# Four chained graph layers: the attention pass and the node stage of each attention layer become one phase

### What does this kernel compute?

```python
h = maximum(layernorm(x), 0)
for l in range(3):
    ht = einsum('nd,rdo->nro', h, W_rel[l])             # 16 products a node: a table of N*16 rows
    h_rel = segment_sum(ht[src, etype], dst) + h @ W_loop[l] + b_rel[l]
    z = (h @ W_gat[l]).reshape(n, 4, 32)
    el, er = sum(z * attn_l[l], -1), sum(z * attn_r[l], -1)
    e = leaky_relu(el[src] + er[dst], 0.2)
    ex = exp(e - segment_max(e, dst)[dst])
    h_gat = segment_sum(ex / segment_sum(ex, dst)[dst] * z[src], dst).reshape(n, 128) + b_gat[l]
    hc = concatenate([h_rel, h_gat], 1) @ W_fuse + b_fuse
    if l == 0:
        hc = hc * sigmoid(concatenate([hc, mean(temporal_weight)], 1) @ W_gate + b_gate)
    h = relu(hc)
x = x + h
```

### What does the change do?

`attend_pass` and `fuse_phase` become one function, `attend_layer`. `attend_plan` places the node work into the steps of the pass: a chunk of up to four tiles may begin (`den`) when the groups that can reach it are summed, one kind of chunk work is done a step (`den`, `fuse`, in the first layer `gate`, in the last `out`), and one tile a step. A tile's relation products are four matmuls of 512 columns ("quarters") at four places of a step, and one more for `z`, `el` and `er`. What is left when the groups end follows as `tail`. `g_table`, `er_table` and `ht` become two each, used in turn. `acc` is cleared at the start of each layer by VectorE and ScalarE. `x` is put into HBM in the first layer and its buffer serves as the second staging buffer until the last layer loads it again. `W_loop` is multiplied with the first half of `W_fuse` at the start of each layer (`wfold`), and the attention vectors with `W_gat` (`wz`). The sums have two PSUM banks in the place of four, the turned one-hot matrices one buffer in the place of two. ScalarE makes all copies of a tile and issues its store. The loops over steps are unrolled.

```diff
+def attend_plan(l):
+    chain_of = ["den", "fuse"] + ["gate"] * (l == 0) + ["out"] * (l == LAYERS - 1)
+    with_tiles, n_steps = l < LAYERS - 1, NG // RING
...
+    for step in range(n_steps):
+        if waiting:
+            t = waiting.pop(0)
+            tiles[step].append(t)
+            splits[step + 1].append(("split", t))
+        if pending:
+            kind, q = pending[0]
+            first = -(-(ready_after(CS[q]) - 1) // RING) + 1
+            if kind != "den" or step >= first:
+                pending.pop(0)
...
+                kinds[step].append((kind, q))
+                if kind == chain_of[-1]:
+                    waiting += tiles_of(q)
...
-        ps = ph.ps("ps", [P, RING, 4 * P])
-        ps_two = ph.ps("ps_two", [P, 2, 512])
+        ps = ph.ps("ps", [P, SUMS, 4 * P])
+        ps_turn = ph.ps("ps_turn", [P, 512])
...
-            with eng.Fori(part.first, part.stop - 1) as i:
-                step(i, 1, False, False)
-                step(i + 1, 0, False, False)
+            for st in range(part.first * 2, part.stop * 2):
+                step(st // 2, st % 2, st == part.first * 2, st == part.stop * 2 - 1)
...
+            st = [ph.sb("st", [P, R16, ROW]), n.x[:, :].rearrange("p (r c) -> p r c", c=ROW)]
...
             def _(pe):
                 def multiply(i, p, s):
-                    pe.wait_ge(added, i * 8 + (4 * p + s + 1))
+                    pe.wait_ge(added, i * 8 + (4 * p + s + 1 + RING - SUMS))
...
                 def turn_hot(i, p, s):
-                    pe.wait_ge(hot_t, i * 8 + (c + 1))
+                    pe.wait_ge(hot_t, i * 8 + (c + 2))
...
                     t.then_inc(x_turned, 1)
+                    for t in new_tiles:
+                        quarter(t, 0)
                     if not first:
                         multiply(*before(i, p), 2)
...
                     if not first:
                         multiply(*before(i, p), 3)
+                    for kind, q in now(kinds, i, p):
+                        node(kind, q)
+                    for t in new_tiles:
+                        quarter(t, 1)
                     multiply(i, p, 0)
+                    for t in new_tiles:
+                        quarter(t, 2)
                     if not final:
                         turn_hot(*after(i, p), 0)
                     multiply(i, p, 1)
                     if not final:
                         for s in range(1, RING):
                             turn_hot(*after(i, p), s)
+                    for t in new_tiles:
+                        quarter(t, 3)
+                    if not final:
                         look_up(*after(i, p))
+                    for t in new_tiles:
+                        scores_of(t)
...
+                    elif kind == "fuse":
...
+                        nc.tensor.matmul(fb[:, 2, 0:w], wfold[:, :], chunk(ht, c), start=True, stop=False)
+                        nc.tensor.matmul(fb[:, 2, 0:w], n.wfuse[:, 0, :], rel[:, 0:w], start=False, stop=False)
+                        nc.tensor.matmul(fb[:, 2, 0:w], n.wfuse[:, 1, :], rt[:, 0:w], start=False, stop=True).then_inc(fused, 1)
...
             def _(act):
+                def keep_quarter(t, u):
...
+                    if u == 0:
+                        if i == 1 and l == 0:
+                            act.wait_ge(x_moved, 16)
+                        if i >= 2:
+                            act.wait_ge(stored_row[i % 2], 16 * (i // 2))
+                    act.wait_ge(made, 5 * i + u + 1)
+                    nc.scalar.copy(st[i % 2][:, 4 * u:4 * u + 4, 0:D], fb[:, u % 2, :].rearrange("p (r o) -> p r o", o=D)).then_inc(took, 1)
+
+                def keep_scores(t):
...
+                    nc.scalar.copy(st[i % 2][:, :, D:ROW], fb[:, 0, 0:D + H].unsqueeze(1).to_broadcast([P, R16, D + H])).then_inc(rows_ready, 1)
...
+                    act.dma_start(tab, st[i % 2][0:full, :, :].rearrange("p r c -> p (r c)")).then_inc(stored_row[i % 2], 16)
...
             def _(dve):
...
+                    nodes = now(kinds, i, p) + now(splits, i, p) + now(takes, i, p)
...
+                    for kind, q in nodes:
+                        node(kind, q)
...
+                    if kind == "take":
+                        v.tensor_copy(d[:, 0:w], chunk(n.acc[:, 2, :], c)).then_inc(taken, 1)
+                    elif kind == "den":
+                        dve.wait_ge(den_made, i + 1)
+                        v.tensor_scalar(d[:, 0:w], fb[:, 2, 0:w], 1e-30, None, ALU.max).then_inc(den_read, 1)
+                        dve.wait_ge(den_read, i + 1)
+                        link(v.reciprocal(d[:, 0:w], d[:, 0:w]))
+                        link(v.tensor_copy(rel[:, 0:w], chunk(n.acc[:, 0, :], c)))
+                        v.tensor_tensor(rt[:, 0:w], chunk(n.acc[:, 1, :], c), d[:, 0:w], ALU.mult).then_inc(gat_ready, 1)
...
-def fuse_phase(nc, n, l, w_rel, table, er_table, out):
...
-            attend_pass(nc, n, l, g_table, er_table, flag_table)
-            fuse_phase(nc, n, l, a["L3_gnn_W_rel"], g_table, er_table, out)
+            attend_layer(nc, n, l, g_table[l % 2], er_table[l % 2], g_table[(l + 1) % 2], er_table[(l + 1) % 2], flag_table, x_table, w_rel, ht_turns[l % 2], ht_turns[(l + 1) % 2], out)
```

More of the change, by code:

```diff
@@ L1374, in _, with tiles_of, drain, attend_layer @@
                         sp.wait_ge(stored_row[1], 16 * (n_tiles // 2))
-                        sp.wait_ge(stored_e, 16 * (1 + n_tiles))
-def attend_pass(nc, n, l, table, er_table, flag_table):
+                        sp.wait_ge(stored_e, 16 * (2 + n_tiles))
+def attend_plan(l):
+    chain_of = ["den", "fuse"] + ["gate"] * (l == 0) + ["out"] * (l == LAYERS - 1)
+    with_tiles, n_steps = l < LAYERS - 1, NG // RING
+    def tiles_of(q):
+        return list(range(CS[q][0], CS[q][0] + CS[q][1])) if with_tiles else []
+    kinds, takes, tiles, splits = ([[] for _ in range(n_steps + 1)] for _ in range(4))
+    pending, waiting = [(kind, q) for q in range(len(CS)) for kind in chain_of], []
+    for step in range(n_steps):
[8 more added lines that the diff above has]
+                pending.pop(0)
+                if kind == "den":
+                    takes[step - 1].append(("take", q))
+                kinds[step].append((kind, q))
+                if kind == chain_of[-1]:
+                    waiting += tiles_of(q)
+    def drain(split, pending, waiting):
+        order = list(split)
+        while pending or waiting:
+            if pending:
+                kind, q = pending.pop(0)
+                order += [("take", q)] * (kind == "den") + [(kind, q)]
+                if kind == chain_of[-1]:
+                    waiting += tiles_of(q)
+            if waiting:
+                t = waiting.pop(0)
+                order += [("tile", t), ("split", t)]
+        return order
+    tail = drain(splits[n_steps], pending, waiting)
+    redo = drain([], [(kind, q) for q in range(len(CS)) for kind in chain_of], [])
+    return kinds, takes, tiles, splits, tail, redo
+def attend_layer(nc, n, l, table, er_table, table_next, er_next, flag_table, x_table, w_rel, ht, ht_next, out):
     KC, KA = 12, 2
+    gating, last = l == 0, l == LAYERS - 1
+    kinds, takes, tiles, splits, tail, redo = attend_plan(l)
+    n_steps = NG // RING
     with Phase(nc, f"att{l}") as ph:
@@ L1397, in attend_pass @@
         er_in = [ph.sem(f"er_in{k}") for k in range(2 * RING)]
-        flags_in = [ph.sem(f"flags_in{p}") for p in range(2)]
+        flags_in = ph.sem("flags_in")
         half_hot, hot_turned, hot_t = ph.sem("half_hot"), ph.sem("hot_turned"), ph.sem("hot_t")
@@ L1440, in before, with steps @@
             return (i, 0) if p else (i - 1, 1)
-        def steps(eng, part, step, finish):
-            step(part.first, 0, True, False)
-            with eng.Fori(part.first, part.stop - 1) as i:
-                step(i, 1, False, False)
-                step(i + 1, 0, False, False)
-            step(part.stop - 1, 1, False, True)
-            finish(part.stop - 1, 1)
+        def steps(part, step, finish, drain):
+            for st in range(part.first * 2, part.stop * 2):
+                step(st // 2, st % 2, st == part.first * 2, st == part.stop * 2 - 1)
+            finish(part.stop - 1, 1)
+            for kind, q in redo if part.extra else tail:
+                drain(kind, q)
@@ new lines, in attend_layer @@
+        gated, sig, h_ready = ph.sem("gated"), ph.sem("sig"), ph.sem("h_ready")
+        turned, x_new, stored = ph.sem("turned"), ph.sem("x_new"), ph.sem("stored")
+        made, took, rows_ready = ph.sem("made"), ph.sem("took"), ph.sem("rows_ready")
+        stored_row = [ph.sem(f"stored_row{k}") for k in range(2)]
+        parted_er, stored_e = ph.sem("parted_er"), ph.sem("stored_e")
+        chunk_done = h_ready if gating else hc_ready
+        d, rt, rel = (ph.sb(name, [P, 4 * P]) for name in ("d", "rt", "rel_v"))
@@ new lines, in attend_layer @@
+        gbias, fbias, wfold = ph.sb("gbias", [P, 1]), ph.sb("fbias", [P, 1]), ph.sb("wfold", [P, D])
```

(198 more changed lines are left out.)

330 lines of the change are left out of this document (85 added, 245 removed).

### Where does the old version spend its time?

One profiled execution on the slowest core, in us unless ns is written; L12 is line 12 of the kernel. 1 busy time (PEld: TensorE's weight loads), 2 busy tenths in 40 slices (PEclk: granted clock), 3 DMA queues, 4 the chain that ended last, 5 costly groups with the idle time before them and its releaser, 6 DMA issues. The chain is left out here.

```text
span 4576.0 us, 56109 instructions
## 1 busy us (share of the span) xinstructions
PE 2796.0 (61%) x15581; PEld 2158.5 (47%) x15581; DVE 2489.7 (54%) x6116; ACT 694.9 (15%) x1169; POOL 2904.4 (63%) x2994
## 2 busy tenths in 40 slices
PE   0565546656566664566627777673777767377776
PEld 0555544444344453343416666431666643166664
DVE  2333345444455552233427777584777769467777
ACT  0000000000000101111222222111222211122221
POOL 0677757777677775777727777333777733377772
PEclk9777877777788886667758888796888878688888
DMA  2222212222122221344434444264444427444441
GB/s 65 62 55 57 56 45 53 57 56 57 48 58 57 57 62 39 83 120 120 157 110 109 108 109 109 71 287 173 109 108 108 108 76 299 172 109 108 108 108 50
DMA packets 211416, 446.67 MB, mean 98 GB/s; under 512 B 110081, under 2 KB 130097, under 8 KB 201851
## 3 DMA queue, kind: packets, MB, share of 16 engines
q0 software_dynamic: 113152, 261.74, 22.7%
q1 hardware_dynamic: 90346, 180.51, 10.4%
q10 hardware_dynamic: 7728, 2.26, 0.2%
HBM read 276.10 MB, written 168.19 MB: 97 GB/s over the span
## 5 line engine op out<-in xcount | busy, mean ns | idle before, releaser
L1461 POOL DMA_INDIRECT att_g<-g_table,c_i x1248 | 1210.4, 970 | 533.9 <-issue 379.3
L647 POOL DMA_INDIRECT conv_g<-h_table,c_src x832 | 787.9, 947 | 300.0 <-issue 240.4
L680 PE MATMUL conv_sums<-conv_oh,conv_g 128*128 128x256 f32 x1664 | 566.1, 500 | 410.0 <-DMA conv_g<-h_table,c_src 382.3
L1490 PE MATMUL att_ps<-att_oh,att_g 128*128 128x128 f32 x2496 | 655.8, 351 | 22.5 <-DVE att_exd L1658 15.7
L680 PEld LDWEIGHTS conv_sums<-conv_oh,conv_g 128*128 128x128 f32 x1664 | 394.5, 248 | 578.9 <-DMA conv_g<-h_table,c_src 483.3
L1491 PE MATMUL att_ps<-att_oh,att_g 128*128 128x128 f32 x2496 | 566.5, 315 | 0.0
L647 POOL DMA_INDIRECT mean_g<-h_table,c_src x416 | 395.4, 950 | 173.6 <-issue 163.8
L1490 PEld LDWEIGHTS att_ps<-att_oh,att_g 128*128 128x128 f32 x2496 | 465.0, 232 | 73.4 <-issue 40.0
L647 POOL DMA_INDIRECT rel_g<-m_table,c_i x416 | 393.1, 945 | 163.9 <-issue 162.4
L1491 PEld LDWEIGHTS att_ps<-att_oh,att_g 128*128 128x128 f32 x2496 | 463.1, 231 | 0.0
L682 PE MATMUL mean_sums<-mean_oh,mean_g 128*128 128x128 f32 x832 | 220.0, 356 | 222.5 <-DMA mean_g<-h_table,c_src 212.0
(11 more groups left out here) (302 smaller groups left out, 4543.5 us busy)
## 6 DMA issues: line engine op xcount, KB each, us to landing
g_table<-fuse_st SPq DMA_DIRECT2D x48, 2080.0 KB, 6.5
g_table<-rel_st SPq DMA_DIRECT2D x12, 2080.0 KB
g_table<-acc SPq DMA_DIRECT2D x12, 2080.0 KB, 8.3
att_g<-g_table,c_i POOLq DMA_INDIRECT x1248, 2.8
conv_g<-h_table,c_src POOLq DMA_INDIRECT x832, 2.5
mean_g<-h_table,c_src POOLq DMA_INDIRECT x416, 2.5
rel_g<-m_table,c_i POOLq DMA_INDIRECT x416, 2.5
att_flags<-flag_table SPq DMA_DIRECT2D x78, 64.0 KB, 2.3
```

The costliest lines, as they stand in the source:

```text
L647: pool.indirect_dma_start(self.g[:, b, j, :], None, self.table, bass.IndirectOffsetOnAxis(ap=self.idx[:, t:t + 1], axis=0)).then_inc(part. ...
L680: ins = mm(self.ps[:, s, 0:2 * WIN], self.g[:, b, j, :], self.oh[:, k, j, :, :].rearrange("p a w -> p (a w)"), start=first, stop=last)
L1461: pool.indirect_dma_start(g[:, k, j, :], None, table, bass.IndirectOffsetOnAxis(ap=n.c_i16[:, t:t + 1], axis=0)).then_inc(part.got[k], 16)
L1490: nc.tensor.matmul(ps[:, s, 0:WIN], g[:, k, j, 0:D], oh[:, k, j, :], start=j == 0, stop=j == TPG - 1, skip_group_check=True)
```

### How fast was the old version?

| | before |
|---|---|
| time, median of three runs (lowest to highest) | 4575.68 us (4573.81 to 4578.93) |
| the profiled execution: own time, span | 4577.8 us, 4576.0 us |
| busy: TensorE, VectorE, ScalarE, GpSimd | 61%, 54%, 15%, 63% |
| DMA read from and written to HBM | 276.10 MB, 168.19 MB |
| gathers of the attention passes on GpSimd | 1248, 970 ns each |
| one reciprocal of a node chunk (512 columns) on VectorE, in the chain that ended last | 3.37 us |

### Faster or slower?

Change in run time: -5.5%.

| | before | after |
|---|---|---|
| time, median (lowest to highest) | 4576.56 us (4573.81 to 4578.93) | 4321.64 us (4319.67 to 4332.93) |
| the profiled execution: span | 4576.0 us | 4319.9 us |
| ratio of the mean times, 95% interval | | 0.9448 [0.9436, 0.946] |

Both medians are of four runs; the kernel before has one run more here than in the table ahead of the change. The change takes 255 us off. These lines of the profile after answer to that table: the busy time of the engines, and the gathers of the attention passes.

What follows compares the result with a forecast made beforehand. GpSimd gathers were taken to pace the attention pass at 20.3 us per step of 16, with VectorE busy 104 of 114 us in node stages. 4576 - 534 + 165 + 95 = 4302 us, range 4210 to 4410.

Steps and rivals of the forecast that it cites:

- 534 us of node stages: Kernel before: two node stages between layers, 249.5 and 232.6 us, and 51.5 us after the last pass, taken off whole.
- 165 us for what is left behind the groups: After the groups end: 75 us twice for remaining tiles, last chunk's chain and drain, and 15 us after the last layer.
- 95 us for longer steps: Attention steps: 2.5 us beyond the slack in some 18 steps of two layers, and 5 us in the last.
- Its mechanism: Between layers: sorted edges finish chunks early, so most of the 534 us leaves the end path; stores fit idle DMA share.
- 75 us for the tiles that are left when the groups end: After the groups, twice: about 17 of 25 tiles are done; the remaining eight, last chunk's chain and drain take 75 us.
- 15 us after the last: End of the kernel: 15 us was estimated for what remains after the last layer.
- 2.5 us for some 18 steps of two layers: Steps with node work: tile matmuls, copies, split, chunk reciprocal and lost buffer overlap add 2.5 us beyond VectorE's slack.
- 5 us in the last layer: Last layer's steps: 5 us of lengthening, counted within the +95 us.
- The 3.5 us per step that VectorE waited for gathers: Attention pass before the change: VectorE's wait for gathers, 52.3 / 15 = 3.5 us per step, taken as slack.
- The forecast's strongest way to a slower kernel: Serial chain of lookup, exponential, products, additions stretches all 78 steps by 4.8 us: about 4582 us; chance of slower 0.05.

### Why was the prediction right, and which of its terms were not?

The forecast was 4302 us, range 4210 to 4410; the kernel takes 4321.64 us. It took 534 us of node stages off the kernel before and put back 165 us for what is left behind the groups and 95 us for longer steps. Its mechanism held: most of the node work goes under gathers that have to be made anyway. This is the main cause of the 255 us. It was shown by taking the overlap away alone: the joined kernel with all its node work behind the groups takes 4622.78 us, 301 us more than with it in the steps and 45 us more than the kernel before. With only the tiles put behind, the span was 4507.5 us, against 4319.9 with all in the steps and 4621.0 with all behind: putting the chunk work into the steps took off 113 us, and the tiles after it 188 us. The other parts of the change (folded weights, scores from one matmul, a barrier less, fewer buffers) give nothing taken together: without the overlap the joined kernel is the slower one. What each of them gives or costs alone is not shown.

Two terms of the sum were mis-sized, in opposite directions: 55 us too little behind the groups, 42 us too much in the steps. That the sum came within 20 us is in part luck.

- *75 us for the tiles that are left when the groups end, with chain and drain, in each of two layers, and 15 us after the last.* From the start of the last step to the next layer's start, or to the end, the joined kernel takes 126, 118 and 46 us; less the 23 to 24 us after which the forecast began to count (read from the kernel before), these are 102, 95 and 23 us: 220 in the place of 165. The number of tiles was about right: nine and eight are left, where eight were forecast, 6.5 us apart at best. Missing was the end: the last tile's store has 53 partitions, and behind its issue the engines stand all but idle for 37 us while DMA moves 25 GB/s, against 286 GB/s while the tail's full tiles are stored (2966 to 2996 us). With this store split into 48 and 5 partitions the kernel took 4265.34 us, and the two layers' tails came to 76 and 68 us, about the 75 that were forecast; some 12 us of idle time remained in each. The gap is no product of the change: the kernel before has the same 35 us at 25 GB/s (3933 to 3968 us), inside the 534 us that the forecast took away whole.
- *95 us of longer steps.* From the first to the last of a layer's 26 steps, the three layers took 53 us more in all. The forecast took 2.5 us for some 18 steps of two layers, for a tile's matmuls, copies and split and a chunk's reciprocal together, and 5 us in the last layer, where 5.7 came. The trace shows that a step with a tile alone often takes 20.2 to 20.5 us, as before, at most 21.8. What stretches is chunk work, most where a tile is in the same step. The timeline of VectorE in the joined kernel, the first reduction of steps 10 to 16 of the first layer (start us, us; in brackets the idle time ahead of it and its releaser):

```profile
2584.14 0.36 DVE L1887 TENSOR_REDUCE att_er<-att_ps_w 128x64 f32<-128x192 f32 x1 [2.61 <-PE att_ps_w L1626]
2604.64 0.36 DVE L1887 TENSOR_REDUCE att_er<-att_ps_w 128x64 f32<-128x192 f32 x1 [3.28 <-PE att_ps_w L1626]
2628.39 0.36 DVE L1887 TENSOR_REDUCE att_er<-att_ps_w 128x64 f32<-128x192 f32 x1
2650.59 0.36 DVE L1887 TENSOR_REDUCE att_er<-att_ps_w 128x64 f32<-128x192 f32 x1 [4.27 <-PE att_ps_w L1626]
2671.48 0.36 DVE L1887 TENSOR_REDUCE att_er<-att_ps_w 128x64 f32<-128x192 f32 x1 [1.94 <-PE att_ps_w L1626]
2692.76 0.36 DVE L1887 TENSOR_REDUCE att_er<-att_ps_w 128x64 f32<-128x192 f32 x1 [2.40 <-PE att_ps_w L1626]
2715.67 0.36 DVE L1887 TENSOR_REDUCE att_er<-att_ps_w 128x64 f32<-128x192 f32 x1
```

The step from 2584.14 us holds a tile and takes 20.5 us; the next holds a tile and `den` and takes 23.75 us, and VectorE goes into the step behind it without any idle time: its own work ended last. So it is again at the next `den` (2692.76 to 2715.67 us). The step from 2628.39 us, with `fuse` and a tile, takes 22.2 us for another reason: at its end VectorE stands idle for 4.27 us until TensorE has done the look-up. The windows view of these two steps:

```profile
core 0: us, PE busy (x) PEld busy (x) DVE busy (x) ACT busy (x) POOL busy (x), PEclk, DMA share, GB/s
2604.64:2628.39 23.75, 17.08 (x135) 13.02 (x134) 21.07 (x48) 11.46 (x19) 17.96 (x20) 1.00 0.63 197
2628.39:2650.59 22.20, 19.82 (x138) 14.80 (x138) 15.44 (x44) 8.28 (x16) 14.63 (x16) 0.92 0.65 193
```

VectorE is busy for 21.07 of 23.75 us in the first, TensorE for 19.82 of 22.20 us in the second, where three products for `fuse` and four of the tile's five come ahead of the look-up. With the tiles behind the groups, twelve of the fifteen `fuse` steps took 20.3 to 20.4 us and three 22.0 to 22.3; with the tiles in place and the reciprocal left out they stayed at 22.2 to 22.5 us. Without the reciprocal, 25 steps of the first layer fell from 533.4 to 519.6 us; with the tiles alone behind the groups, to 517.1 us; without any node work in them they took 507.4 us. The forecast also had no term for TensorE's clock: in two stretches of 114 us with tiles in the steps it was granted 0.96 and 0.94 of its higher level, 2.4 GHz, on average, against 0.84 and 0.83 in the attention passes before, and a 128x128 matmul of the sums took 309 and 316 ns on average, against 344 and 350. How much of the 42 us this gave is not shown.

The 3.5 us per step that VectorE waited for gathers before the change were indeed slack that was used up. The waits view of the joined kernel while the first layer makes tiles (total us, times, longest):

```profile
POOL att_g L1538 <- issue: 70.5, 231, 0.4
DVE att_er L1887 <- PE att_ps_w L1626: 31.9, 11, 4.6
...
POOL att_g L1538 <- PE att_ps L1605: 21.1, 10, 4.1
```

There VectorE no longer waits for gathers but for TensorE's look-up, and GpSimd waits 21 us for buffers that TensorE's products free: in the steps that stretch, the pace has gone from GpSimd to the work of VectorE and TensorE. The forecast's strongest way to a slower kernel, every step at 25.1 us, did not come: no step is over 23.8 us, and most steps without node work take 20.2 us, with two banks of sums and one buffer for the turned one-hot matrices: fewer buffers cost nothing there.

### What carries over to other kernels?

Where a phase is paced by one engine (here gathers at 20.3 us a step) and the next by others, placing the second's work into the first's steps can be worth its time less what cannot start early; here the steps paid most where several pieces met on one engine. Count the end of such a tail by its transfers, piece by piece: here a ragged last tile left 37 us idle, longer than five full tiles take at 6.5 us. A single slow instruction (here the reciprocal, 3.4 us for a full chunk) is the first candidate to spread or replace once it sits in a paced loop: leaving it out took 34 us off the kernel.

### What did the runs show of the hardware?

Behind the store of 53 partitions, 882 KB, stood 37 us of nearly idle machine at 25 GB/s and a DMA share of 0.06, which is one engine in 16; while stores of 128 partitions ran, DMA moved 286 GB/s at a share of 0.69, from which one engine is estimated at 26 GB/s, and 882 KB on it at 34 us. Split into 48 and 5 partitions, the gap fell to some 12 us. This agrees with the Trainium skill, "DMA: Bandwidth & Descriptors", section "Why a DMA increments its semaphore by 16 and not by 1": a transfer is spread over the largest number of engines up to 16 that divides the outermost dimension (of more than one element) of both its sides, which is 1 for 53, 5 for 5, and 16 for 48 and 128.
